# A graph network's edge sort: the order of work in a sort step and in a block on TensorE and VectorE

## The edit

Three orders are changed, and no instruction is added or taken away. VectorE makes the one-hot of the next step inside `place`, behind the places that need no late count, rather than ahead of `place`. TensorE does the late count of a step ahead of the big count of the next. In a block TensorE does `count_sources` ahead of `spread`.

```diff
--- before.py
+++ after.py
@@ -796,8 +796,8 @@
                     pe.wait_ge(rows_taken, b * GROUPS_ALL + 2)
                     count(i0 + n)
                     with pe.Fori(i0, i1) as i:
+                        count_late(i)
                         count(i + n + 1)
-                        count_late(i)

                 def turn_cols(b, h):
                     pe.wait_ge(codes_made, b + 1)
@@ -839,14 +839,14 @@
                     for q in range(Q):
                         if q + 1 < Q:
                             turn_cols(n * Q + q + 1, (q + 1) & 1)
+                        count_sources(n * Q + q, q & 1)
                         spread(n * Q + q, q & 1, n * (Q // 2) + (q >> 1))
-                        count_sources(n * Q + q, q & 1)
                 turn_cols((QUADS - 1) * Q, 0)
                 for b in range((QUADS - 1) * Q, BLOCKS):
                     if b + 1 < BLOCKS:
                         turn_cols(b + 1, (b + 1) & 1)
+                    count_sources(b, b & 1)
                     spread(b, b & 1, b >> 1)
-                    count_sources(b, b & 1)
                 mm(hist, m.zeros[:, 0:P], m.zeros[:, 0:BLOCKS], start=False, stop=True, skip_group_check=True)\
                     .then_inc(hist_done, 1)

@@ -949,6 +949,7 @@
                     n_part = made_one(v.tensor_tensor(part[:, :, :], away[:, :, :], here[:, :, :], ALU.mult))
                     need(n_part)
                     n_whole = made_one(v.tensor_tensor(whole[:, :, :], part[:, :, :], trash[:, :, :], ALU.add))
+                    find(i + 1, n)
                     dve.wait_ge(late_counted, i + 1)
                     n_over = made_one(v.tensor_tensor(over[:, :, :], ps_late,
                                                       late_base[:, :].unsqueeze(2).to_broadcast([P, Q, C]), ALU.add))
@@ -974,7 +975,6 @@
                     dve.wait_ge(base_made, n + 1)
                     find(i0, n)
                     with dve.Fori(i0, i1) as i:
-                        find(i + 1, n)
                         place(i, n)
                     dve.sem_inc(taken, 1)

```

## The program it belongs to

```python
edge_index = jnp.stack([src, dst])
x = _layernorm(x + _L0_gnn_ref(x, src, dst, edge_type_8, ...))    # message by type, segment sum, GRU
x = _layernorm(x + _L1_gnn_ref(x, edge_attr_16, ..., src, dst))   # weights from edge features, segment sum
x = _layernorm(x + _L2_gnn_ref(x, ..., edge_index, edge_type_8))  # two relational convolutions, log softmax
x = _layernorm(x + _L3_gnn_ref(x, edge_index, ...))               # sheaf diffusion over edges, uses node degrees
```

## The kernel as it stood

| | |
|---|---|
| time, median of 3 runs | 15739.07 us (15727.29 to 15740.26) |
| the profiled execution: time, span | 15722.2 us, 15720.4 us |
| PE, DVE, ACT, POOL busy, share of the span | 76%, 69%, 51%, 33% |
| indirect stores of the sort: first and last start | 310.5 us, 5619.4 us |
| one-hot of a step: count, mean | 200, 999 ns |

### Profiler output for the unedited kernel

How to read it: one execution, slowest core, us unless ns; L and a number is a source line. 1 busy time by engine, 2 the same in 40 slices (tenths; PEclk the granted TensorE clock), 3 DMA queues, 4 the chain that set the end, 5 groups by cost and what they waited for, 6 DMA issues and landing times. The chain is left out here.

```text
span 15720.4 us, 429738 instructions
## 1 busy us (share of the span) xinstructions
PE 11932.1 (76%) x146289; PEld 8277.7 (53%) x146290; DVE 10808.4 (69%) x19718; ACT 8074.7 (51%) x16130; POOL 5205.4 (33%) x4771
## 2 busy tenths in 40 slices
PE   1444555544455559969999979979978999999998
PEld 0111111111111136658888866656656888888886
DVE  4434444343344348878888878878878999999998
ACT  2434444444444446646666646656654555555554
POOL 1777777777777720001111100000001111111111
PEclk9555555555555579989999989999998999999998
DMA  8222333222233248842222238868872223333232
GB/s 224 74 81 83 89 91 91 82 82 77 86 89 91 90 138 229 229 139 108 108 102 108 108 102 235 235 195 235 235 189 74 85 85 85 85 86 84 85 85 68
DMA packets 1721891, 1905.31 MB, mean 121 GB/s; under 512 B 981549, under 2 KB 1429103, under 8 KB 1696207
## 3 DMA queue, kind: packets, MB, share of 16 engines
q1 hardware_dynamic: 1602775, 1863.79, 40.0%
q0 software_dynamic: 116864, 39.75, 1.6%
q10 hardware_dynamic: 2078, 0.15, 0.0%
HBM read 1449.57 MB, written 453.42 MB: 121 GB/s over the span
## 5 line engine op out<-in xcount | busy, mean ns | idle before, releaser
L688 POOL DMA_INDIRECT rec<-sort_ring,sort_idx x3520 | 4089.1, 1162 | 1527.5 <-issue 1389.0
L1381 DVE TENSOR_TENSOR e_full<-e_feats,e_masks 128x3840 bf16<-128x3840 bf16 x1179 | 2523.8, 2154 | 350.7 <-ACT e_feats L1339 309.1
L1294 PE MATMUL e_acc<-e_full,e_sel 128*128 128x384 bf16 (+1 forms) x11760 | 2119.6, 327 | 271.8 <-DVE e_full L1381 271.8
L1530 PE MATMUL e_acc<-e_outer,e_sel 128*128 128x272 f32 x7840 | 1896.5, 397 | 3.9 <-DVE e_outer L1625 3.9
L778 PE MATMUL sort_ps_count<-sort_hot,upper_b 128*128 x400 | 231.9, 580 | 2196.1 <-DVE sort_hot L903 2184.7
L1337 ACT CAST e_masks<-e_kind 128x1280 bf16<-128x1280 fp8e4 x1179 | 1482.8, 1258 | 631.6 <-DVE e_full L1381 582.6
L903 DVE TENSOR_TENSOR sort_hot<-sort_keys,sort_row 128x800 f32 x200 | 199.7, 999 | 2317.7 <-ACT sort_keys L703 2275.1
L1530 PEld LDWEIGHTS e_acc<-e_outer,e_sel 128*128 128x128 f32 x7840 | 1459.1, 190 | 281.1 <-issue 4.1
L1294 PEld LDWEIGHTS e_acc<-e_full,e_sel 128*128 128x128 fp8e4 x11760 | 1060.7, 97 | 934.3 <-issue 298.3
L703 ACT ACTIVATE sort_keys<-key,sort_key_bias x800 | 173.0, 287 | 2592.3 <-POOLq L684 2192.8
L751 ACT ACTIVATE sort_made<-sort_ps_count,sort_window_bias 128x1024 fp8e4<-128x1024 f32 (+1 forms) x1274 | 1385.5, 1170 | 0.0
(11 more groups left out here) (463 smaller groups left out, 23087.1 us busy)
## 6 DMA issues: line engine op xcount, KB each, us to landing
e_hot<-stream SPq DMA_DIRECT2D x888, 480.0 KB, 3.8
stream<-sort_made SPq DMA_DIRECT2D x98, 2568.0 KB
e_sel<-stream SPq DMA_DIRECT2D x1176, 160.0 KB, 2.7
e_st<-stream SPq DMA_DIRECT2D x99, 1888.0 KB, 7.3
sheaf_gather<-stream SPq DMA_DIRECT2D x393, 384.0 KB, 3.1
e_hot<-stream SPq DMA_DIRECT2D x294, 448.0 KB, 3.5
tail<-sort_made SPq DMA_DIRECT2D x98, 660.0 KB
sheaf_by_dst<-tail SPq DMA_DIRECT2D x491, 128.0 KB, 3.0
```

Source lines behind the costliest of these rows:

```text
L688: nc.gpsimd.indirect_dma_start(out=rec[q], out_offset=bass.IndirectOffsetOnAxis(ap=idx[:, s, q, c:c + 1], axis=0), in_=ring[:, s, q, c, :] ...
L1294: last = mm(acc[h][:, 0:cols_all], now[:, n * P:(n + 1) * P], full[q & 1][:, n, :], start=j == 0, stop=j == NT - 1)
L1381: v.tensor_tensor(full[q & 1][:, :, 0:cols].rearrange("p j (t k f) -> p j t k f", t=TYPES, k=3), feats[q & 1][:, :, :, :].unsqueeze(2).to_ ...
L1530: last = mm(acc[h][:, 0:cols], sel[q & 1][:, n, :], outer[q & 1][:, n, :], start=j == 0, stop=j == NT - 1)
```

## Measured

About level: a run takes 0.33% more time than it did.

With the change the kernel took 15791.1 us (median of 10 runs, 15760.88 to 15811.57), beside 15740.85 us of the kernel before (10 runs, 15716.75 to 15754.36). The ratio is 1.0033, with a 95% interval of 1.0023 to 1.0042: slower, by about 50 us.

A forecast was written before the change was run, and what follows sets the result against it. The prediction took GpSimd's indirect stores to set the sort's pace, with VectorE's indices always early. It summed 15739 + 1 (first step) + 1.7 (last two blocks) to about 15741 us, range 15718 to 15762.

The forecast's parts named there:

- 15739 + 1 + 1.7: Whole kernel: starting time 15739 us, +1 us at the sort's first step, +1.7 us in its last two blocks.
- GpSimd sets the pace of the sort: Sort stage: GpSimd's 3520 indirect stores, busy 4089.1 us, set the pace; indices from VectorE are always there early.
- An estimated 4 us: Each of the sort's 176 steps: 4 us go away between the arrival of keys and the finished indices.
- about 1 us later: First step of the sort: GpSimd waits for indices and the one-hot now stands in line, estimated +1 us.
- put it back by 1.7 us: Last two blocks of the sort: moved small matmuls start the first spreading at about 5597.1 instead of 5595.35, +1.7 us.
- The way to a slower kernel: Sort: 134.5 us of waits for stores in flight grow by a third, to about 15785 us; slower by over 0.2%: 0.05.
- none of them lies on GpSimd's path: Sort steps: the 4 us saved in each of 176 steps do not shorten GpSimd's path.
- 4 us of idle time more: Each sort step: VectorE gets the saved 4 us as additional idle time.
- The rival: Blocks: TensorE's source sums ahead of spreading delay stores and the tail; that reorder alone about 1.003; no chance stated.

## Afterwards

### Why the prediction was wrong

The prediction was 15741 us, 15718 to 15762, with nine chances in ten that the time would stay within 0.2%. The kernel took 15791.1 us beside 15740.85 us before. (The terms, 15739 + 1 + 1.7, add up to 15742 rather than 15741, which changes nothing here.)

**What held.** GpSimd sets the pace of the sort, and it was predicted not to wait for the indices: it waited 0.6 us for them in all. An estimated 4 us were to go away between the arrival of keys and the finished indices: in a step that waits for keys they were 7.56 us and are 3.27 us (3015.73 to 3023.29 us before, 3012.91 to 3016.18 us after), and none of that reached the end. The first store was to come about 1 us later: 310.5 became 311.7 us. In the last two blocks the sums of one-hots of sources, now ahead of the spreading, were to put it back by 1.7 us: that stretch grew by 1.5 us. The way to a slower kernel that was named, a third more waiting for stores in flight, did not come: 134.5 us became 141.6 us.

**The step that failed** was that of the 4 us a step "none of them lies on GpSimd's path", so that the step part of the change was put at nothing but 1 us at the start: it took the time that VectorE's instructions take, and their order, as free while VectorE has idle time, and each store's time as fixed. The term is missing from the sum altogether; it measured 41.2 us, the growth of GpSimd's busy time. GpSimd's stores of before took 1162 ns on average, with a median of 967 ns; that distance, 688 us over 3520 stores, lies nearly all in stores that began under one of four instructions of VectorE, and it was not asked where it lay. A smaller step failed too: VectorE was to get 4 us of idle time more in each step. The change takes no work away, so idle time could only move: ahead of the one-hot, for keys, it fell from 2275.1 to 1792.7 us, and ahead of the readout, for TensorE's count, it rose from 31.4 to 476.9 us.

**The cause, as shown.** The slowdown comes from stores of GpSimd that are held while VectorE multiplies two operands in SBUF (L932, the product of the counts read out and the one-hot, 128x800, 0.98 us, once a step). After the change more stores start inside that product. Of the stores that began 0.06 to 0.8 us behind the start of such a product there were 31 in the kernel before and 131 in the kernel after, in the 175 steps that the trace has of 176, and each was held, on average 0.71 and 0.61 us. They ended 0.84 us after the end of the product (0.836 to 0.844 us in 9 of 10 in the kernel after), so a held store does nearly all of its 0.97 us of work only when the product is done. Stores that began as far behind the start of the reduction of L938, as long but with one operand, took nothing extra (86 stores before, mean 0.0 us), nor did those behind the start of the readout of L924, whose other operand is in PSUM (173 stores, no mean excess).

The Trainium skill, "SBUF — State Buffer", section "Who interferes with whom", has a reason for it: VectorE's second operand in SBUF comes through a read port that it shares with GpSimd, the lock on that port is exclusive, and an instruction of GpSimd that reads SBUF meets it. That an indirect store, whose indices lie in SBUF, is such a reader is inferred here. By the same section a reduction never contends on trn2, and the trace agrees. It also tells of a probe in which a `tensor_tensor` did not stall a DMA; the stores here are indirect and were held, and for them the measurement decides. Nor does the trace bear out that the issue order decides who blocks, as the section says: with the store first, by up to 0.3 us, the product was not blocked but took 0.99 us on average (88 cases in the kernel before).

Whether a product meets the start of a store is no accident of each step. Keys are made when GpSimd frees a place, so in a step that waits for them VectorE's chain begins at a fixed moment of GpSimd's beat of 1.27 us (the time from one start of a store to the next), and in many of these steps every instruction behind it falls on the same moment of the beat. Before, in a typical such step, the product began 3.66 us after the keys and 0.02 us behind the start of a store, a place that costs nothing; with the one-hot moved, it waited for that one-hot's own count (476.9 us of idle time behind TensorE, where there had been 31.4), began 7.33 us after the keys, and 0.15 us ahead of a store. In the kernel before 91 products began 3.60 to 3.72 us after the keys, and 6 of them held a store, for 4.5 us in all; in the kernel after 47 began 7.27 to 7.39 us after the keys, and every one held a store, for 34.0 us. That is half of the growth; the other half is spread over the remaining steps, at several distances from the keys. The cost behind the product rose from 25.4 to 84.3 us, that behind the one-hot fell from 36.3 to 18.4 us, and together they put on 41.0 us: that is GpSimd's growth in busy time, 41.2 us, and all but 0.7 of the 41.7 us by which the last store came later.

Two runs show that it is this place in the beat and not the new order as such. The changed kernel with one more reduction of about half a microsecond ahead of the product took 0.9997 of the time of the kernel before (0.9985 to 1.0009), its cost behind the product was 7.4 us, its last store 53.5 us earlier than in the changed kernel. The kernel before, in its old order, with two such reductions took 1.0022 (interval from 1.0010 to 1.0033), its cost behind the product was 73.0 us, its last store 26.8 us later.

**The rival**, that the source sums ahead of the spreading carry the loss, falls: with that part alone the kernel took 1.0004 (0.9988 to 1.0020) and the last store came 7.7 us later, while with the step part alone (the one-hot moved and the late count ahead of the big one) it took 1.0019 (1.0010 to 1.0029) and the last store came 39.7 us later.

**What stays open.** The ratio stands for some 50 us and the sort for 43 (5652.4 to 5695.7 us at its end). The interval of the ratio, 36 to 66 us, holds the 43, and what follows the sort differs with the granted clock. Each number of a trace is from one execution, so differences of a few us, like the 7.7 us of the block part, are not explained. Why the one-hot met fewer stores after the change was not tried. The traces place most of it in steps in which it did not wait for keys: there its cost fell from 24.6 us (60 one-hots) to 13.2 us (103), and where it did wait from 11.7 us (140) to 5.2 us (97).

### What to carry to other kernels

Where the median time of a store is well below the mean, ask what it overlaps before calling idle time of the other engine free: an engine that is off the critical path can still hold up the instructions of the critical engine. When two engines are locked to one beat through a ring, moving an instruction changes the moment at which everything behind it meets the other engine, and the cost can go either way with no more and no less work done. Such a change is read from the durations of the pacing engine's instructions, and a short delay ahead of the suspect, once in each kernel, tells place in the beat from order.

### What the runs showed of the hardware

- In the kernels before and after, a GpSimd indirect store that starts 0.05 to 0.8 us behind the start of VectorE's product of two operands in SBUF is held and ends 0.84 us after that product. One that starts ahead of it, or up to 0.03 us behind, runs its 0.97 us undisturbed, and the product is hardly lengthened (L932, means in the kernel before: 1.01 us with a store up to 0.02 us ahead, 1.04 us with one up to 0.03 us behind, 0.98 us where it held a store).
- The cost is therefore a step, and not smooth, in the moment at which VectorE starts: from nothing to 0.8 us within 0.1 us, and then down to nothing over 0.8 us.
- Adding work to VectorE took 53.5 us off the sort in one kernel and put 26.8 us on in another.
